# A fused graph layer: Pool's additions moved in the turn, edge sums one group earlier, one row of x instead of two normalised by ScalarE

**Profile.** How to read it: one execution, slowest core, us unless ns; L and a number is a source line. 1 busy time by engine, 2 the same in 40 slices (tenths; PEclk the granted TensorE clock), 3 DMA queues, 4 the chain that set the end, 5 groups by cost and what they waited for, 6 DMA issues and landing times.

```text
span 548.7 us, 16029 instructions
## 1 busy us (share of the span) xinstructions
PE 515.1 (94%) x3184; PEld 419.0 (76%) x3185; DVE 515.3 (94%) x2013; ACT 500.5 (91%) x1675; POOL 361.7 (66%) x408
## 2 busy tenths in 40 slices
PE   3699999999999999999999999999999999999980
PEld 2578878788788788788887777878888788788870
DVE  6889999999999999999999999999999999999952
ACT  2289999999999999999999999999999999999981
POOL 5657666667667667666676666766676677677631
PEclk9999999999999999999999999999999999999995
DMA  4356566565565555555655555555565565565311
GB/s 125 109 164 198 181 189 184 169 184 178 170 178 178 174 177 173 181 179 163 191 181 160 181 163 176 171 178 178 165 188 180 161 190 178 163 185 182 118 41 54
DMA packets 102105, 91.07 MB, mean 166 GB/s; under 512 B 13160, under 2 KB 89445, under 8 KB 102084
## 3 DMA queue, kind: packets, MB, share of 16 engines
q0 software_dynamic: 15760, 51.43, 28.5%
q1 hardware_dynamic: 86324, 39.41, 25.4%
HBM read 65.19 MB, written 25.60 MB: 165 GB/s over the span
## 4 chain that ended last, share of the span: by engine, by line
PE 87%; DVE 7%; issue 2%; ACT 1%; POOL 1%; DVEq 0%; ACTq 0%; POOLq 0%
PE agg_ps L998 22%; PE h_ps L1021 15%; PE y_ps L1031 14%; PE h_ps L1011 11%; PE h_ps L1012 8%; PE h_ps L1013 8%; PE x_ps L984 8%; DVE result L835 1%; DVE stats L758 1%; DVE x_hat L791 1%; DVE one_hot L816 1%; ACT squares L581 0%; DVE agg_lo L809 0%; PE agg_ps L911 0%; DVE mean_var L767 0%
## 5 line engine op out<-in xcount | busy, mean ns | idle before, releaser
L300 POOL TENSOR_TENSOR result<-result,x_keep 128x512 f32<-128x512 f32 x97 | 122.7, 1265 | 90.3 <-DVE result L835 90.3
L998 PE MATMUL agg_ps<-one_hot,edges 128*128 128x88 f32 (+1 forms) x1176 | 144.7, 273 | 0.1
L998 PEld LDWEIGHTS agg_ps<-one_hot,edges 128*128 128x128 f32 x1176 | 140.3, 193 | 0.4 <-issue 0.4
L1031 PEld LDWEIGHTS y_ps<-w3c,h 128*128 128x128 f32 x784 | 102.8, 191 | 48.2 <-issue 45.9
L464 POOL TENSOR_TENSOR x_keep<-x_in,beta_all 128x512 f32 (+1 forms) x98 | 127.0, 1297 | 15.4 <-issue 8.6
L835 DVE SCALAR_TENSOR_TENSOR result<-y_ps,rstd,gamma_all 128x128 f32<-128x128 f32 x392 | 109.3, 338 | 0.2
L1031 PE MATMUL y_ps<-w3c,h 128*128 128x128 f32 x784 | 103.4, 275 | 1.4 <-ACT y_ps L573 1.4
L1021 PE MATMUL h_ps<-h,w2s 128*128 128x512 f32 x196 | 104.2, 613 | 0.1
L581 ACT ACTIVATE squares<-y_ps 128x128 f32<-128x128 f32 x392 | 102.3, 280 | 0.0
L305 POOL DMA_DIRECT2D out_dram<-result x97 | 54.6, 563 | 61.3 <-POOL result L300 61.3
L530 ACT ACTIVATE x_hat<-x_in,neg_mean,rstd 128x128 f32<-128x128 f32 x196 | 85.2, 484 | 0.0
(11 more groups left out here) (108 smaller groups left out, 757.1 us busy)
## 6 DMA issues: line engine op xcount, KB each, us to landing
edges<-in_edge_attr_dram SPq DMA_DIRECT2D x588, 64.0 KB, 1.9
x_in<-in_x_dram POOLq DMA_DIRECT2D x98, 256.0 KB, 2.9
out_dram<-result POOLq DMA_DIRECT2D x97, 256.0 KB, 2.5
dst_i<-in_dst_dram SPq DMA_DIRECT2D x1, 195.3 KB
out_dram<-result SPq DMA_DIRECT2D x1, 168.0 KB
w<-in_L_gnn_W_dram SPq DMA_DIRECT2D x2, 64.0 KB, 2.4
dst_win<-in_dst_dram,row_i POOLq DMA_INDIRECT x5, 2.6
w2s<-in_L_gnn_W_dram SPq DMA_DIRECT2D x1, 64.0 KB, 2.6
```

The costliest lines, as they stand in the source:

```text
L300: eng.tensor_tensor(r, r, kept(t), ALU.add).then_inc(s_out, 1)
L998: last = pe.matmul(sums[:, :, q:q + n], edges[:, t.ring(EDGE_BUFS), w, :], hots[:, w, :, 0:n], start=True, stop=True)
L1031: last = pe.matmul(y[:, r * P:(r + 1) * P], h2[:, t.ring(PAIR), r * P:(r + 1) * P], w3c[:, :], start=False, stop=(r == ROWS - 1), skip_gro ...
```

**Starting point.**

| | before |
|---|---|
| time, median of 3 | 551.32 us |
| profiled execution: time, span | 550.34 us, 548.7 us |
| PE busy | 515.1 us (94%) |
| VectorE (DVE) busy | 515.3 us (94%) |
| ScalarE (ACT) busy | 500.5 us (91%) |
| Pool busy | 361.7 us (66%) |
| chain that ended last | PE 87%, DVE 7% |
| L464, x + beta on Pool | 98 of 1297 ns |
| L300, result + kept x on Pool | 97 of 1265 ns |
| L530, one row of x on ScalarE | 196 of 484 ns |
| L791, one row of x on VectorE | 196 of 415 ns |
| L782, negative mean, between 250 and 360 us | 21 of 413 ns |
| wait of L776 for L758 on VectorE | 21 times, 4.4 us in all |

**Computes.**

```
h   = relu(layernorm(x))                       # x: 50000 x 128, f32
agg = segment_sum(edge_attr, dst, 50000)       # 50000 edges x 128, sorted by dst
h   = concat([h, agg]) @ W1 + b1 ; h = relu(h)
h   = relu(h @ W2 + b2)
h   = h @ W3 + b3
out = x + layernorm(h) * gamma + beta
```

**Modification.** ScalarE normalises one of the four rows of a group instead of two, and VectorE three. Pool loads x first in its turn, then waits until VectorE has made the negative mean of the group two ahead, then does the addition of beta, and then the addition to the result and the store as before. The one-hot matrix, the product that sums the edges, and the two copies of the sums are made one group further ahead.

```diff
-ACT_ROWS = 2
+ACT_ROWS = 1
...
+            def wait_for_scaling(t):
+
+                if not there(t):
+                    return
+                pool.wait_ge(s_nmean, t.g + 1)
...
                     wait_for_slot(at(LOAD_X_AHEAD))
+                    load_x(at(LOAD_X_AHEAD))
+                    wait_for_scaling(at(2))
                     keep_x(at(3))
-                    load_x(at(LOAD_X_AHEAD))
                     if not is_last(at(-2)):
                         add_and_store(at(-2))
...
-                    copy_agg(at(1))
+                    copy_agg(at(2))
...
                     low_x(at(1))
-                    low_agg(at(1))
+                    if not is_first(at(2)):
+                        low_agg(at(2))
                     normalise(at(2))
                     if is_first(at(2)):
                         copy_first_located()
-                    make_one_hot(at(2))
+                        make_one_hot(at(2))
+                    if not is_first(at(3)):
+                        make_one_hot(at(3))
                     if is_first(at(2)):
                         for k in range(1, TILES):
                             subtract_bounds(k)
+                        low_agg(at(2))
...
                     turn_x(at(1))
-                    sum_windows(at(1))
+                    sum_windows(at(2))
```

**Outcome.** The kernel now needs 5.2% more time.

The changed kernel takes 580.76 us against 551.45 us of the kernel before, a ratio of 1.052 (95% interval 1.051 to 1.054): slower by 29.3 us. The prediction had the direction, and 567 us; the time lies above its range.

The account below looks back on a forecast made before the run. TensorE set the pace before, 5.21 us a group (5.15 busy); after the change VectorE with Pool would, at 3.4 + 1.83 to 2.04 + 0.12, a 5.4 us turn. Some 90 groups at 0.18 add 16 us: 567 us, range 541 to 574.

Parts of the forecast that it names:

- the sum: VectorE's turn: Pool's end at 2.8, plus 0.34 and 0.25, then 1.83 to 2.04 and 0.12, making 5.4 us.
- the two instructions that it used: On VectorE, the normalisation and the negative mean, both said to stand still while a Pool addition runs.
- Over some 90 groups, 0.18 us each is 16 us: Whole loop: each group's turn grows by 0.18 us, in all 16 us over some 90 groups.
- The forecast's own terms: VectorE's turn: normalisation ends at 3.4 us, 1.83 to 2.04 up to the next negative mean, 0.12 for that.
- the 0.27 that was counted: Pool's wake-up in each turn: its additions begin about 0.27 us after VectorE's scalings start.
- the way to the other side: Pool starts sooner or held rows catch up: VectorE's turn 5.05 to 5.1, TensorE limits, 545 us; faster 0.27.

**Why the forecast had the direction right and the size wrong.**

**The main cause.** The change put both of Pool's additions, 2.5 us in one run, between VectorE's negative mean and the rows that VectorE normalises, and gave VectorE a third row behind them. In the trace VectorE gets on with these rows only when Pool's addition has ended: it has begun the first one, and the next instruction behind the rows comes 0.53 us after Pool's end. So a turn, counted from the scalings of one group's result to those of the next, became one serial chain: Pool's start 0.26 to 0.34 us after the scalings begin, 2.5 us of additions, 0.53 for what is left of three rows, 2.04 of other VectorE work, 5.35 to 5.42 us together in three turns of four. VectorE's PSUM reads (the scalings and the two low parts), which should cover the additions, last only 2.24. With Pool's second addition made over two of the four rows (0.73 us instead of 1.28) and nothing else altered, Pool was done when the normalisation wanted to start, the turn fell to 5.06, and the kernel took 549.4 us instead of 580.8. That is 31.4 us, more than the 24.5 that the turns had lost, because the kernel before stood still behind Pool too: its four turns take 20.82 us, against 20.53 with the half addition.

**It takes the order and the row together.** On the kernel before, Pool's new order alone gave 552.7 us against 551.9, and the third row alone 561.3. Under Pool's old order the row costs about 9 us, because part of it runs in the time in which the negative mean stood still before (384 ns in the mean, 143 with the third row). Under the new order there is no such slack, and the row adds its full 0.25 us to the chain: 575.6 us with the new order and the row (sums as before) against 552.7 with the order alone, 23 us.

**What was right.** The forecast said that the normalisation would be held longer (0.6 us instead of 0.4), that the negative mean would be freed, and that the turn would be "5.4 us, set by VectorE with Pool". The changed kernel's trace shows each: a negative mean of 0.13 us, a hold of 0.61 (normalisation reached at 313.97, Pool's end at 314.58), turns of 5.35 to 5.42 in three of four. So the direction was no luck.

**What was too wide.** The rule behind it, that a VectorE instruction with all its data in SBUF stands still while a Pool addition runs, holds here for the normalisation and the negative mean, and not for the rest. In the kernel before, Pool adds from 307.52 to 308.79, and VectorE's reciprocals and its aggregation of the statistics, with all their data in SBUF, run beside it:

```profile
307.95 0.18 DVE L776 RECIPROCAL rstd<-std 128x4 f32<-128x4 f32 x1 [0.21 <-DVE stats L758]
308.05 0.35 DVE L767 BATCH_NORM_AGGREGATE mean_var<-stats 128x2 f32<-128x6 f32 x4
308.31 0.15 DVE L826 RECIPROCAL rstd<-std 128x4 f32<-128x4 f32 x1
```

In the changed kernel, where Pool adds nothing at that time, they last as long:

```profile
311.19 0.18 DVE L783 RECIPROCAL rstd<-std 128x4 f32<-128x4 f32 x1
311.29 0.35 DVE L774 BATCH_NORM_AGGREGATE mean_var<-stats 128x2 f32<-128x6 f32 x4
311.55 0.15 DVE L833 RECIPROCAL rstd<-std 128x4 f32<-128x4 f32 x1
```

Here this did not change the sum, since the two instructions that it used are held. The Trainium skill, on its page "SBUF — State Buffer", section "Who interferes with whom", names a narrower set: a VectorE instruction with two SBUF inputs, beside a GpSimd (Pool) instruction that reads SBUF, or one in a two-port mode, which tensor_scalar can enter. By the Trainium skill the two share a port pair there, and the loser is blocked, not slowed in proportion. The trace agrees: the negative mean has two SBUF inputs and the normalisation is a tensor_scalar, VectorE goes on with them only behind Pool's end, and its PSUM reads beside the same additions keep their 0.68 us. Whether the normalisation runs in a two-port mode, no run shows.

**The step that failed: the sum.** "Over some 90 groups, 0.18 us each is 16 us" was too small in one term and lacked another.

- The turn's mean. Four turns take 21.94 us, 5.49 each, against 20.82 before: 0.28 us a turn. The forecast's own terms add up to 5.34 for a plain turn and, with the 0.21 us that VectorE stands idle once in four turns, to 5.55 for the fourth; that is 5.39 in the mean, its 0.18 above 5.21. The plain turns came near it, at 5.35 to 5.42. The fourth is 5.78, and that is the larger part of the miss: VectorE goes later there from the negative mean to the scalings (0.23 instead of 0.12 us), and Pool starts 0.40 behind the scalings instead of the 0.27 that was counted. From the first to the last scalings the change cost 24.5 us, not 16.
- The start. The forecast said that the sums made a turn ahead only open slack, and put them at nothing. ScalarE goes through its list in order, and its copy of the first group's sums now stands ahead of its first normalised row and waits 5.60 us for them; the first scalings came at 43.84 instead of 38.39 us. With the sums put back one group the kernel took 575.6 us instead of 580.8, so this is 5.1 us, and the turns stayed as long. Two more pairs of runs say nearly the same: with the third row and Pool's old order 565.9 us with the sums ahead and 561.3 without, with the new order and two rows 557.3 and 552.7, 4.6 us each (the kernel before differs by 0.4 us between the chips of these pairs).

The two terms, 8 to 9 and 5 us, make the 14 us between 567 and 580.8.

**A premise that did not hold.** The forecast took TensorE's 5.15 busy microseconds a group for its pace, with 5 us to win at most. With half of Pool's second addition TensorE went through groups at 5.06, and its 2865 matmuls from 40 to 500 us, 89.5 groups, are 5.14 a group with the longer fourth turn in it. The busy time that the records give to the same 32 matmuls is no fixed cost: 5.12 us a group there (458.68 us in 89.5 groups) and 5.38 in the changed kernel (452.15 us in 84.0). So a busy share of 98 or 99% does not prove a limit. The trace of the kernel before had a sign of it: its first three turns, from the scalings at 38.39 us, take 4.95 to 4.96 us each.

```profile
43.34 1.13 DVE L835 SCALAR_TENSOR_TENSOR result<-y_ps,rstd,gamma_all 128x128 f32<-128x128 f32 x4
```

The wrong premise did not change the direction here. For the way to the other side, in which the rows are not held, the forecast named 545 us; 549.4 with the half addition, less the 5.1 of the late start, is an estimate of 544.3, which no run shows.

**What to carry to other kernels.**

Before moving an engine's work "beside" another's, add up both lengths from the trace, with the wake-up in front: 0.3 + 2.5 us of additions do not fit behind 2.24 us of PSUM reads, and the rest becomes a hold on the next instruction that Pool's addition stops, here the normalisation. Which instructions it stops is read from the trace one by one: the reciprocals and the aggregation of the statistics ran on beside it. Where one engine already holds up another, a shift in order can look free (552.7 against 551.9 us) and take away the slack that would have absorbed the next piece of work. Price a change to a pipelined loop in three sums: the mean turn over the whole loop body, the first pass in which in-order queues meet data that is not there yet, and the end.

**What was not expected of the hardware.**

- The held rows catch up part of the hold. Without one, three rows take 0.77 us from their start to the next instruction (with Pool's second addition halved); held, the next instruction comes 0.53 us after Pool's end (315.11 behind 314.58). With two rows it comes 0.26 us after Pool's end, instead of 0.51 from their start (early in the kernel before). A hold costs about 0.25 us less than its length, as if the first row's start-up were done while it waits. That reading is inferred; the numbers are not.
- Pool wakes sooner in turns written out behind the loop than in the loop. In the unrolled turns behind the loop of the changed kernel its first addition starts 0.09 to 0.10 us after the scalings, in the loop 0.26 to 0.40, and those turns take 5.18 instead of 5.35 to 5.78. Timeline of the changed kernel:

```profile
527.20 1.13 DVE L842 SCALAR_TENSOR_TENSOR result<-y_ps,rstd,gamma_all 128x128 f32<-128x128 f32 x4
527.29 1.27 POOL L470 TENSOR_TENSOR x_keep<-x_in,beta_all 128x512 f32<-128x512 f32 x1 [0.75 <-DVE neg_mean L789]
```

  In the loop Pool's waits and addresses are computed from the turn's number; that this is the cause was not tried.
